# State-space mixer: the order of decay, masks, result and convolution taps inside a step

### What does this kernel compute?

```python
proj = x @ Win.T                      # x_ssm, z, Bm (keys), Cm (queries), dt
xc = silu(causal_conv(x_ssm, conv_w_x))   # 4 taps; Bc and Cc likewise
decay = exp(dt * A); dtx = dt * xc
def step(h, inp):
    h = dec_t * h + dtx_t * B_t
    return h, einsum('bhpn,bhn->bhp', h, C_t)
y = y * rsqrt(mean(y * y) + 1e-6) * silu(z)
out = y @ Wout.T
```

### What does the change do?

On TensorE the order for c = 0 and for c > 0 is now written out: projections are issued one half (batch of 512 tokens) at a time, in c = 0 the first scores come ahead of the mean square and the second scores between two halves, and for c > 0 the first turned keys come ahead of the turned values. On VectorE the second mask comes behind the values' product (`dtx`), and the result's product (`ynT`) stands ahead of the last tap of the second piece instead of behind it. On ScalarE the third piece's tap comes ahead of the squares for c = 0. On GpSimd the decay of the queries comes ahead of `newton` for c = 1 and 2 (for c = 3 it stays behind), and there `scaled` comes ahead of `causal`. The bodies of `scores`, `turn_x`, `turn_B`, `result`, `state` and `output` are the statements of before, made into functions.

```diff
@@ -325,13 +325,13 @@
-                    mean_square(g, (c - 1) % CH)
-                for h in range(2):
-                    if h and c == 0 and u and todo:
-                        n, i = todo.pop(0)
+                def half(k, b):
+                    if todo:
+                        n, i = todo[k]
                         _, slot, used = order(it, n)
-                        proj(NP // 2 * (p + 1), used, i, slot)
+                        proj(NP // 2 * (p + 1), used, i, slot, batches=(b,))
...
@@ tensor: the new order @@
+                if c == 0:
+                    scores(0)
+
+                    if not first(it, u, c):
+                        mean_square(g, (c - 1) % CH)
+                    half(0, 0)
+                    scores(1)
+                    half(0, 1)
+                    turn_x()
+                    turn_B(0)
+                    turn_B(1)
+                    half(1, 0)
+                    half(1, 1)
+                    result()
+                    state()
+                    half(2, 0)
+                    half(2, 1)
+                    output()
+                else:
+
+                    if not first(it, u, c):
+                        mean_square(g, (c - 1) % CH)
+                    scores(0)
+                    scores(1)
+                    half(0, 0)
+                    half(0, 1)
+                    turn_B(0)
+                    turn_x()
+                    turn_B(1)
+                    half(1, 0)
+                    half(1, 1)
+                    result()
+                    state()
+                    half(2, 0)
+                    half(2, 1)
+                    output()
 
             def trip(it, last=False):
                 for u in range(2):
@@ scalar @@
...
+                if c == 0:
+                    act.preload_act_table_set("natural_log_exp_and_others")
+                    wait(act, s.diff_ready, g + 1)
+                    act.activation(flat, flat, ACT.Exp).then_inc(s.exp_done, 1)
+                    if not first(it, u, c):
+                        root(g)
+                    tap_of(0)
+                    keep_B(0)
+                    keep_B(1)
+                    tap_of(1)
                     if more:
-                        n, i, slot, uses = args(k)
-                        tap(1 - u, n, i, slot)
-                        high(weights_split_after(i, it + u, 1 - u, last), n + 1)
-                        n, i, slot, uses = args(k - 1)
-                        fin(1 - u, n, i, slot, uses)
-                if more and c == CH - 1:
-                    n, i, slot, uses = args(2)
-                    fin(1 - u, n, i, slot, uses)
+                        fin_of(0, c)
+                    tap_of(2)
+                    wait(act, s.y_done, g + 1)
+                    act.activation(squares(c), both(bank[0]), ACT.Square).then_inc(s.sq_done, 1)
+                    if more:
+                        fin_of(1, c)
+                else:
+                    act.preload_act_table_set("natural_log_exp_and_others")
+                    wait(act, s.diff_ready, g + 1)
+                    act.activation(flat, flat, ACT.Exp).then_inc(s.exp_done, 1)
+                    if not first(it, u, c):
+                        root(g)
+                    if more and c > 0:
+                        fin_of(2, c - 1)
+                    tap_of(0)
+                    keep_B(0)
+                    keep_B(1)
+                    tap_of(1)
+                    if more:
+                        fin_of(0, c)
+                    wait(act, s.y_done, g + 1)
+                    act.activation(squares(c), both(bank[0]), ACT.Square).then_inc(s.sq_done, 1)
+                    tap_of(2)
+                    if more:
+                        fin_of(1, c)
+                    if more and c == CH - 1:
+                        fin_of(2, c)
 
             def trip(it, last=False):
                 for u in range(2):
@@ -781,27 +835,37 @@
                 q = slice(c * 128, (c + 1) * 128)
                 bk = [b[:, :].rearrange("p (b h d) -> p b h d", h=2, d=P) for b in bank]
 
-                def conv_of(k):
+                def conv_of(k, j):
                     for n, i in todo[k:k + 1]:
-                        conv(1 - u, i, order(it, n)[1], (p + 1) * NC + i)
-                        low(weights_split_after(i, it + u, 1 - u, last))
-
-                if not first(it, u, c):
-                    mean(g)
-                wait(dve, s.exp_done, g + 1)
-                for h in range(2):
+                        if PIECES[i][0] != BZ:
+                            conv_tap(1 - u, i, order(it, n)[1], (p + 1) * NC + i, j)
+                        if j == TAPS - 1:
+                            low(weights_split_after(i, it + u, 1 - u, last))
+
+                def mask(h):
+                    if h == 0:
+                        wait(dve, s.exp_done, g + 1)
                     wait(dve, s.scores_ready, 2 * g + h + 1)
                     flat = L[c % 2][:, h, :, :].rearrange("p b q -> p (b q)")
                     dve.tensor_tensor(flat, bank[2 + h][:, :], flat, ALU.mult).then_inc(s.masked_done, 1)
+
+                if not first(it, u, c):
+                    mean(g)
+                mask(0)
                 wait(dve, s.xT_ready, g + 1)
                 if c == 0:
                     wait(dve, s.pair_tabs, p + 1)
                 wait(dve, s.dtx2_done, p * (CH - 1) + c)
                 dve.tensor_tensor(dtx[:, :, :, :], bk[0], spread(tab_of(u, 0, c)), ALU.mult).then_inc(s.dtx_done, 1)
-                conv_of(0)
-                conv_of(1)
+                mask(1)
+                conv_of(0, 1)
+                conv_of(0, 2)
+                conv_of(0, 3)
+                conv_of(1, 1)
+                conv_of(1, 2)
                 wait(dve, s.y_ready, g + 1)
                 dve.tensor_tensor(m.ynT[u][:, :, q], both(bank[0]), m.conv[u][BZ][:, :, q], ALU.mult).then_inc(s.y_done, 1)
+                conv_of(1, 3)
                 if c < CH - 1:
                     wait(dve, s.sadd_ready, p * (CH - 1) + c + 1)
                     if c > 0:
@@ -809,7 +873,9 @@
                         dve.tensor_tensor(row4(S[:, :, :, :]), row4(bk[2]), row4(Sdl[:, :, :, :]), ALU.add).then_inc(s.S_done, 1)
                     else:
                         dve.tensor_copy(row4(S[:, :, :, :]), row4(bk[2])).then_inc(s.S_done, 1)
-                conv_of(2)
+                conv_of(2, 1)
+                conv_of(2, 2)
+                conv_of(2, 3)
                 if out is not None:
                     n, chunk = out
                     at, slot, _ = order(it, n)
@@ -1063,28 +1129,46 @@
             def step(it, p, u, c, more):
                 g = p * CH + c
                 prev = not first(it, u, c)
-                if prev:
-                    newton(g)
-                if c > 0:
-                    decay(p, u, c)
-                if c < CH - 1:
+                if c == 0:
+                    if prev:
+                        newton(g)
                     differences(p, u, c + 1)
                     wait(pool, s.diff_sub, g + 2)
+                    if c == 0:
+                        wait(pool, s.pair_tabs, p + 1)
                     wait(pool, s.dtx_done, g + 1)
                     pool.tensor_tensor(dtx2[:, :, :, :], dtx[:, :, :, :], spread(tab_of(u, 1, c)), ALU.mult)\
                         .then_inc(s.dtx2_done, 1)
                     causal(c + 1)
-                    if c > 0:
-                        wait(pool, s.S_done, p * (CH - 1) + c)
-                        pool.tensor_tensor(Sdl[:, :, :, :], S[:, :, :, :], spread(tab_of(u, 2, c)), ALU.mult)\
-                            .then_inc(s.sdl_done, 1)
-                elif more:
-                    differences(p + 1, 1 - u, 0)
+                    if prev:
+                        scaled(g, 1 - u, CH - 1)
+                elif c < CH - 1:
+                    decay(p, u, c)
+                    if prev:
+                        newton(g)
+                    differences(p, u, c + 1)
                     wait(pool, s.diff_sub, g + 2)
-                if prev:
-                    scaled(g, u if c else 1 - u, (c - 1) % CH)
-                if c == CH - 1 and more:
-                    causal(0)
+                    if c == 0:
+                        wait(pool, s.pair_tabs, p + 1)
+                    wait(pool, s.dtx_done, g + 1)
+                    pool.tensor_tensor(dtx2[:, :, :, :], dtx[:, :, :, :], spread(tab_of(u, 1, c)), ALU.mult)\
+                        .then_inc(s.dtx2_done, 1)
+                    wait(pool, s.S_done, p * (CH - 1) + c)
+                    pool.tensor_tensor(Sdl[:, :, :, :], S[:, :, :, :], spread(tab_of(u, 2, c)), ALU.mult)\
+                        .then_inc(s.sdl_done, 1)
+                    scaled(g, u, c - 1)
+                    causal(c + 1)
+                else:
+                    if prev:
+                        newton(g)
+                    decay(p, u, c)
+                    if more:
```

(6 more changed lines are left out.)

### Where does the old version spend its time?

The page is one execution under the profiler, slowest core; times in us unless marked ns, Lnnn a source line. Parts: engine busy times, 40 slices in busy tenths (PEclk is TensorE's granted clock), DMA queues, the critical chain, the costliest instruction groups (busy, mean ns, idle before and its releaser), DMA issues. The chain is left out here.

```text
span 2089.9 us, 32789 instructions
## 1 busy us (share of the span) xinstructions
PE 1806.2 (86%) x11504; PEld 1443.7 (69%) x11504; DVE 1366.5 (65%) x2036; ACT 1064.5 (51%) x1807; POOL 824.0 (39%) x825
## 2 busy tenths in 40 slices
PE   5688998998998989989989987298887989898997
PEld 3367777777877777777777866276665667676765
DVE  6567877777787777777778752377764555545553
ACT  4366656666566566566566562111105645545453
POOL 4115444544454444454355454110002434434341
PEclk7799999999999999999999997689997999999999
DMA  4112232322332322332232222500001000000000
GB/s 133 41 31 82 71 86 83 67 79 82 69 84 74 82 66 81 77 77 78 75 76 72 72 70 53 193 0 1 0 1 37 1 1 11 2 11 1 11 1 11
DMA packets 175882, 112.10 MB, mean 54 GB/s; under 512 B 8788, under 2 KB 172408, under 8 KB 175480
## 3 DMA queue, kind: packets, MB, share of 16 engines
q1 hardware_dynamic: 174952, 108.56, 19.1%
q10 hardware_dynamic: 784, 1.47, 0.2%
HBM read 107.12 MB, written 2.88 MB: 53 GB/s over the span
## 5 line engine op out<-in xcount | busy, mean ns | idle before, releaser
L745 DVE SCALAR_TENSOR_TENSOR conv<-piece,w,conv 128x1022 f32<-128x1022 f32 (+2 forms) x480 | 612.1, 1278 | 151.2 <-ACT conv L582 140.2
L77 PE MATMUL piece<-xnT_hi,w_hi 128*128 128x512 f32 x768 | 326.9, 426 | 29.5 <-DVE conv L745 17.9
L79 PE MATMUL piece<-xnT_hi,w_lo 128*128 128x512 f32 x768 | 307.5, 400 | 0.0
L78 PE MATMUL piece<-xnT_lo,w_hi 128*128 128x512 f32 x768 | 306.8, 400 | 0.0
L2043 DVE TENSOR_REDUCE at_nm<-at_S 128x1 f32<-128x128 f32 (+3 forms) x256 | 119.5, 486 | 196.1 <-PE at_S L1835 195.5
L1039 POOL TENSOR_TENSOR rn<-r 128x128 f32<-128x128 f32 x64 | 25.7, 401 | 517.5 <-ACT r L602 517.5
L582 ACT ACTIVATE conv<-piece,w 128x1024 f32<-128x1024 f32 x160 | 177.6, 1110 | 89.3 <-PE piece L79 89.3
L593 ACT ACTIVATE conv<-conv 128x1024 f32<-128x1024 f32 x160 | 169.4, 1058 | 104.2 <-DVE conv L745 103.5
L1963 ACT ACTIVATE at_P<-at_S,at_nm 128x128 f32<-128x128 f32 (+3 forms) x256 | 136.1, 532 | 163.3 <-DVE at_nm L2043 162.5
L77 PEld LDWEIGHTS piece<-xnT_hi,w_hi 128*128 128x128 f32 x768 | 149.3, 194 | 67.1 <-issue 25.1
L79 PEld LDWEIGHTS piece<-xnT_hi,w_lo 128*128 128x128 f32 x768 | 148.2, 193 | 34.1
(11 more groups left out here) (277 smaller groups left out, 3998.4 us busy)
## 6 DMA issues: line engine op xcount, KB each, us to landing
L<-cs_rows SPq DMA_DIRECT2D x64, 512.0 KB, 5.1
ecs<-ecs_rows SPq DMA_DIRECT2D x48, 512.0 KB, 5.6
rsB<-rs_rows SPq DMA_DIRECT2D x128, 128.0 KB, 3.0
w<-in_w_pack SPq DMA_DIRECT2D x16, 778.0 KB, 4.9
conv<-in_x SPq DMA_DIRECT2D x8, 512.0 KB, 6.1
wo<-in_w_out SPq DMA_DIRECT2D x8, 256.0 KB, 2.8
mi_ew<-in_expert_w SPq DMA_DIRECT2D x1, 2048.0 KB
conv<-in_woT SPq DMA_DIRECT2D x1, 2048.0 KB, 16.5
```

Source lines behind the costliest of these rows:

```text
L77: pe.matmul(out, w[0], x[0], start=first, stop=False)
L78: pe.matmul(out, w[0], x[1], start=False, stop=False)
L79: return pe.matmul(out, w[1], x[0], start=False, stop=last)
L745: dve.scalar_tensor_tensor(dst, piece[slot][:, :, 0:T - k], tap_w(u, ch, TAPS - 1 - k), dst, ALU.mult, ALU.add)\
```

### How fast was the old version?

| what | value |
|---|---|
| median of the timed runs | 2079.1 us |
| the profiled execution's own time | 2091.7 us |
| its span in the profile | 2089.9 us |
| TensorE busy | 1806.2 us (86%) |
| VectorE / ScalarE / GpSimd busy | 1366.5 / 1064.5 / 824.0 us |
| TensorE busy, 300 to 600 / 600 to 900 / 900 to 1200 us | 274.9 / 277.0 / 277.1 us of 300 each |
| granted TensorE clock in these three stretches | 0.99 / 0.98 / 0.98 |
| VectorE busy in these three stretches | 226.1 / 222.7 / 222.6 us |

### What happened to the run time?

The edit saved 0.6% of the run time.

The change took the median to 2067.5 us (15 runs, 2059.9 to 2073.0), against 2080.4 us for the kernel before in the same 15 rounds (2069.7 to 2088.9). The ratio is 0.994 with a 95% interval of 0.9926 to 0.9954: about 13 us faster, where 27 were forecast from 2079.1. The two profiled executions stand 24.5 us apart (spans 2089.9 and 2065.4 us), but the one of before, 2091.7 us, was slower than every timed run of it, so the traces overstate the gain; they are read here for where the waits lie.

The account below looks back on a forecast made before the run. TensorE was taken to bound the mixer, so only its waits could be won: 32 us in 48 steps, 43 in all 64, less some 15 taken back, leaving about 27; 2052 us predicted, range 2030 to 2077.

Parts of the forecast that it names:

- GpSimd's waits: TensorE's waits for the queries' decay and the scaled values: about 10 of 32.7 us and 16 of 19.7 won in 48 steps.
- The sum: Waits won on TensorE for decay, scaled values and squares: 32 us for 48 steps, 43 us for all 64.
- the keys' turn: On TensorE, the first transpose of the keys now stands directly behind VectorE's mean; part of some 15 us taken back.
- the take-back: Some 15 us subtracted for TensorE's waits at piece buffers, in c = 3, and for VectorE's mean before the keys' transpose.
- its rival: VectorE, held in order, frees piece buffers later: new waits of 0.6 us in 64 steps, 2092 us; slower had chance 0.07.
- the GpSimd term: TensorE's waits for decay and scaled values in 48 steps: about 10 us and 16 us won.
- the smallest term: In front of TensorE's mean square: 6 of 10.5 us won, the result's product standing one 1.28 us tap earlier on VectorE.
- the wait in c = 3: TensorE's wait for the decay where GpSimd keeps root, then decay: stays, about 22 of the 32.7 us.

### Why the prediction had the direction and missed the size

The forecast was 2052 us, 27 under the time before; measured were 2067.5 us, ratio 0.994 (0.9926 to 0.9954), 13 us faster.

**The main cause.** The change is two moves that pay and a bundle that takes more than half of it back. With only two moves made on the kernel before (the result's product ahead of a piece's last tap on VectorE, and the decay ahead of the root on GpSimd), the kernel took 2046.4 us (three runs), ratio 0.9822 (0.9764 to 0.9881): 37 us less than the kernel before in the same rounds. The full change has ratio 0.994, so the other edits, on TensorE, on the masks and on ScalarE, cost about 1.2%, some 20 us. The leading part of the gain is the product ahead of the tap: alone it gave 2064.2 us (0.9921), and with it alone put back behind the tap the full change took 2087.0 us (1.0045). GpSimd's new order alone gave nothing, 2080.9 us (0.9993); on top of the product's move it took the time from 2064.2 to 2046.4 us, about 18, where the two intervals just meet.

**Bound by TensorE's waits: right, but not the whole.** The forecast said TensorE bounds the mixer and only its waits can be won. Its idle time from 300 to 1200 us was 71.0 us before, 58.9 after, and 54.7 with the two moves only. TensorE's own work got shorter too, at a higher granted clock; the forecast had nothing for that, and its size is worked out at the end.

**GpSimd's waits: right in mechanism, sized too low.** The forecast was that with the decay ahead of the root the waits for the scaled values and for the decay lose 16 of 19.7 and 10 of 32.7 us. They lost all 19.7 and 22.6. The forecast left about 22 us to c = 3; in the trace before, c = 3 held about 18 (2.3 and 0.7 us by turns), and 10.1 were left after. The step whose rows were read was given as c = 1; it is c = 2 (its timeline shows the carried state's product, and the next step is c = 3), which changes no price, since c = 1 and 2 share their order.

**The step that failed: the other edits, priced at next to nothing.** The sum counted 43 us for the two moves over all 64 steps and took back 15 for side effects. The two moves by themselves gave 37, more than the 27 forecast for everything, so the shortfall lies in the rest. Of TensorE's new order the forecast priced only the keys' turn, in the take-back; the masks' order stood only in its rival; ScalarE's exchange had no price. On ScalarE, the third piece's tap ahead of the squares for c = 0 makes TensorE wait 2.00 us once in eight steps, 12.0 us in the 900; its undoing took the full change to 2060.5 us, with overlapping intervals. The tap waits for the step's last projection, so the squares behind it come after all of TensorE's projections of that step. With that exchange undone the full change still had ratio 0.9922 (0.9893 to 0.9951), above the two moves only, so TensorE's and the masks' order together cost time as well. Added to the two moves, TensorE's new order alone gave 2054.9 us, 8.5 more, and the masks' order alone 2057.4 us, 11 more, where VectorE then waits 75.1 instead of 46.0 us for the turned values. These two have intervals that overlap that of the two moves, so each price by itself is likely and not shown.

**A second step that failed: pricing each wait by itself.** The forecast added the waits up and credited the move of the result's product with only 6 of the 10.5 us in front of the mean square. But these waits lie one behind another in a loop. TensorE makes the result, VectorE multiplies it when its taps allow, ScalarE squares it, and TensorE needs the squares for the next step's first product. If GpSimd's waits alone go, TensorE reaches that point earlier and waits there: 26.6 us for the squares where it had been 9.8, and 17.0 us in front of the projections instead of 5.8. So the GpSimd term, 26 of the 32 us of the sum for 48 steps, was worth 0 by itself, and the smallest term was the one that lets the others count. Moving the product ahead of one 1.28 us tap took the wait in front of the mean square from 10.5 to 0.4 us in the kernel with that edit only. That the two moves together came to 37 us, near the 43 of the sum, is luck as far as its single prices go.

The Trainium skill, in "PSUM — Partial Sum Buffer", section "Engine vs sequencer instructions", says that the queues of ScalarE, VectorE and GpSimd are strictly first in, first out. The trace agrees for ScalarE: with VectorE's product done at 645.76, ScalarE's squares started at 647.73, behind the tap that began at 646.41.

**The take-back.** The forecast took back 15 us for piece buffers, the wait in c = 3 and VectorE's mean. The buffers did hold TensorE longer (8.0 to 21.0 us in the 900), and the keys' turn waited 0.8 us for the mean. Not in it were the state's sum, now behind the tap, for which the scores wait 7.8 us, and the squares' 12.0. The rival way to a slower kernel was that VectorE, held for the turned values before its second mask and for the result before a tap, frees piece buffers later, with 0.6 us more in each of 64 steps. Its 2092 us (0.6 us in 64 steps on top of 2052 would be 2090) did not come, and the product's place before the tap is what paid. The hold before the second mask is real: it is the masks' order above, and when that was added to the two moves, the output pieces' wait rose from 12.1 to 15.2 us.

### What carries over to other kernels?

Waits of a bound engine are not a sum: before a wait is counted as a gain, follow the engine to its next need and ask which engine delivers that, and from which place in its list. In a software pipeline, put the short instruction that another engine waits for ahead of long work that nobody waits for yet, here 0.68 us of product ahead of a 1.28 us tap, and never put an instruction that waits for the bound engine's latest work in front of one that feeds it. When a change has many small exchanges, try them one at a time and in pairs on the kernel before: here two of them were worth three times the whole, and one of these two was worth nothing without the other.

### What did the runs show of the hardware?

The clock took part in the gain. In the kernel before, the result's product of a c = 3 step began after an idle 2.33 us, and the clock fell to its lower level within half a microsecond: the groups of four start 0.23 us apart and then 0.43, in this timeline of TensorE.

```profile
633.88 0.44 PE L375 MATMUL scan<-L,dtx 128*64 128x128 f32 x4 [2.33 <-POOL conv L1061]
634.12 0.51 PE L379 MATMUL scan<-conv,S 128*64 128x128 f32 x4
634.35 0.71 PE L375 MATMUL scan<-L,dtx 128*64 128x128 f32 x4
634.77 0.71 PE L379 MATMUL scan<-conv,S 128*64 128x128 f32 x4
635.20 0.71 PE L375 MATMUL scan<-L,dtx 128*64 128x128 f32 x4
```

The mean granted clock of the three stretches was 0.99, 0.98, 0.98 before and 1.00 in all three with the two moves only, where no idle time in front of a TensorE group was longer than 1.55 us (2.4 before). Two more kernels whose idle times stayed under 1.6 us, the two moves with TensorE's order and with the masks' order, also had 1.00 in all three. The profiled executions are one of each kernel, so this is an observation beside the waits and not a cause shown by itself; in the full change a wait of 2.00 us, at 648.37, was followed by no fall.

What the clock was worth can be estimated from the 900 us before and with the two moves only:

```profile
300.00:1200.00 900.00, 829.01 (x5721) 686.81 (x5720) 671.38 (x762) 563.89 (x701) 442.58 (x450) 0.98 0.30 77
```

```profile
300.00:1200.00 900.00, 845.33 (x5923) 698.20 (x5922) 698.16 (x790) 589.78 (x731) 458.25 (x465) 1.00 0.31 79
```

A matmul kept TensorE busy 144.9 ns on average before and 142.7 ns with the two moves. For the 5721 matmuls of the first row the second kernel would need about 31 us less, by this estimate: 18 us less idle time and 12.5 us less busy time, which goes with the clock.

The mean clock recorded with each run shows it too. In one set of rounds the ten runs of the kernel before went from 2070.8 us at 0.960 to 2088.5 us at 0.945. The orders still differ at one and the same clock, though the runs come from different rounds: at 0.951 a run of the kernel before took 2081.4 us, one of the full change 2067.5 us and one with the two moves only 2051.0 us.

The Trainium skill, in "TensorE: Matmul & The Clock Gate", section "Wait — 56ns, not 53.3ns?", gives 426.7 ns from start to start for a product of 512 columns at 1.2 GHz. The trace of the kernel before agrees where the clock was low: projections of 512 columns started at 672.70 and 673.13, 0.43 us apart. The longest idle times of TensorE in the 8 us before that were 1.24 and 0.94 us, so this fall did not follow one of the longest waits.

```profile
672.70 0.63 PE L77 MATMUL piece<-xnT_hi,w_hi 128*128 128x512 f32 x1
673.13 0.63 PE L78 MATMUL piece<-xnT_lo,w_hi 128*128 128x512 f32 x1
```
